# Where TensorE makes the first score tile of an attention unit: before or after the weighting of the partial key tile

**Profiler page.** One profiled execution on the slowest core, in us unless ns is written; L12 is line 12 of the kernel. 1 busy time (PEld: TensorE's weight loads), 2 busy tenths in 40 slices (PEclk: granted clock), 3 DMA queues, 4 the chain that ended last, 5 costly groups with the idle time before them and its releaser, 6 DMA issues.

```text
span 248.0 us, 6602 instructions
## 1 busy us (share of the span) xinstructions
PE 231.4 (93%) x2212; PEld 154.0 (62%) x2212; DVE 216.5 (87%) x504; ACT 162.7 (66%) x305; POOL 93.5 (38%) x120
## 2 busy tenths in 40 slices
PE   7799999789999999999989899879999999999992
PEld 3758344357776677677757577647766656666562
DVE  2687899988999999999999988983889998878786
ACT  2578799558777778877847676654675656565651
POOL 7400000321444323444419533098664931131310
PEclk9799999979999999999999999999999999999999
DMA  6980000085566766657685649554000000100001
GB/s 219 433 357 3 1 1 0 0 143 114 133 147 146 169 137 141 146 127 145 157 144 125 142 102 170 130 121 92 4 0 3 0 0 0 45 0 0 0 1 42
DMA packets 71546, 23.81 MB, mean 96 GB/s; under 512 B 67758, under 2 KB 71015, under 8 KB 71399
## 3 DMA queue, kind: packets, MB, share of 16 engines
q1 hardware_dynamic: 71328, 23.47, 39.3%
q10 hardware_dynamic: 199, 0.09, 0.1%
HBM read 6.26 MB, written 0.52 MB: 27 GB/s over the span
## 4 chain that ended last, share of the span: by engine, by line
DVE 42%; PE 28%; issue 17%; ACT 5%; POOL 2%; DVEq 2%; DMA 1%; ACTq 0%; POOLq 0%
DVE halves L678 14%; DVE w_att L663 9%; DVE x_tok L844 5%; DVE v_lo L821 4%; ACT g_hi L533 4%; PE ps_s L907 3%; PE ps_s L909 3%; PE ps_s L908 3%; PE ps_o L907 2%; PE ps_o L909 2%; PE ps_o L908 2%; PE ps_t L907 2%; PE ps_t L909 2%; PE ps_t L908 2%; POOL halves L297 2%
## 5 line engine op out<-in xcount | busy, mean ns | idle before, releaser
L297 POOL TENSOR_SCALAR halves<-w_att,scaled 128x640 f16<-128x640 f32 x48 | 44.8, 950 | 103.6 <-DVE scaled L672 103.6
L442 ACT ACTIVATE w_att<-w_att,shift 128x589 f32<-128x589 f32 (+1 forms) x64 | 49.9, 781 | 32.2 <-DVE w_att L663 32.1
L678 DVE SCALAR_TENSOR_TENSOR halves<-w_att,scaled,halves 128x640 f16<-128x640 f32 x64 | 58.0, 926 | 1.2 <-POOL halves L297 1.2
L663 DVE TENSOR_SCALAR_CACHE_REDUCE w_att<-ps_s 128x589 f32<-128x589 f32 (+1 forms) x64 | 48.3, 765 | 3.7 <-PE ps_s L909 3.7
L907 PE MATMUL ps_o<-pt,v_hi 128*128 128x128 f16 x256 | 48.0, 222 | 2.6 <-DMA pt<-halves 2.6
L908 PE MATMUL ps_o<-pt,v_hi 128*128 128x128 f16 x256 | 47.7, 221 | 0.0
L909 PE MATMUL ps_o<-pt,v_lo 128*128 128x128 f16 x256 | 47.7, 221 | 0.0
L907 PE MATMUL ps_s<-kv_hi,g_hi 128*128 (+2 forms) x128 | 37.3, 292 | 2.8 <-DVE w_att L663 2.8
L908 PE MATMUL ps_s<-kv_lo,g_hi 128*128 (+2 forms) x128 | 37.3, 291 | 0.0
L528 ACT ACTIVATE v_hi<-ps_s 128x512 f32<-128x512 f32 x36 | 21.5, 597 | 22.0 <-PE ps_s L909 21.9
L909 PE MATMUL ps_s<-kv_hi,g_lo 128*128 (+2 forms) x128 | 31.5, 292 | 0.0
(11 more groups left out here) (168 smaller groups left out, 492.4 us busy)
## 6 DMA issues: line engine op xcount, KB each, us to landing
w_s<-in_w_ffn SPq DMA_DIRECT2D x1, 3456.0 KB, 14.9
pt<-halves SPq DMA_TRANSPOSE x64, 2.8
x_tok<-in_x SPq DMA_DIRECT2D x2, 256.0 KB, 4.1
w_att<-in_wk_t SPq DMA_DIRECT2D x1, 512.0 KB, 4.5
w_att<-in_wq_t SPq DMA_DIRECT2D x1, 512.0 KB, 5.8
w_att<-in_wv_t SPq DMA_DIRECT2D x1, 512.0 KB, 6.5
pt<-in_L_xattn_Wo SPq DMA_DIRECT2D x1, 512.0 KB, 7.4
out<-x_tok SPq DMA_DIRECT2D x1, 256.0 KB, 2.4
```

The costliest lines, as they stand in the source:

```text
L297: pool.tensor_scalar(halves[:, p, t, :, 0, :], probs[:, p, t, :, :], scaled[:, p * QT + t:p * QT + t + 1], 1.0, ALU.mult, ALU.mult).then_i ...
L442: act.activation(e, e, ACT.Exp, scale=-1.0, bias=shift[:, c], accum_out=denom[:, c]).then_inc(exp_done, 1)
L663: dve.tensor_scalar(w_att[:, bass.ds((p * QT + t) * PADDED, KEYS)], ps_s[bank][:, 0:KEYS], -EXP_SCALE, None, ALU.mult, ALU.min, accum_out= ...
L678: dve.scalar_tensor_tensor(halves[:, p, t, :, 1, :], probs[:, p, t, :, :], scaled[:, p * QT + t:p * QT + t + 1], halves[:, p, t, :, 0, :], ...
```

**Starting point.**

| what | value |
|---|---|
| time, median of 3 runs (lowest, highest) | 248.83 us (248.19, 249.76) |
| the profiled execution's own time | 249.82 us |
| its span in the trace | 248.0 us |
| TensorE busy | 231.4 us, 93% |
| VectorE busy | 216.5 us, 87% |
| ScalarE busy | 162.7 us, 66% |
| GpSimd busy | 93.5 us, 38% |
| chain that ended last, by engine | DVE 42%, PE 28%, issue 17%, ACT 5% |

**Reference program.**

```python
def xattn(x, latents):                     # x: media, 77 tokens; latents: 512 tokens; 2 sequences, 8 heads of 128
    xn, ln = layernorm(x), layernorm(latents)
    q = ln @ Wq + bq
    kv = concatenate([xn, ln], axis=1) @ Wkv + bkv          # 512 + 77 = 589 keys
    k, v = split(kv, 2)
    sim = einsum('bhid,bhjd->bhij', q * 128 ** -0.5, k)     # scores
    attn = softmax(sim, axis=-1)
    out = einsum('bhij,bhjd->bhid', attn, v)                # weighting
    return out.reshape(b, 512, 1024) @ Wo + bo

x = x + tanh(g_xattn) * xattn(ctx, layernorm(x))
x = x + tanh(g_ffn) * moe(layernorm(x))   # 8 experts (top 2 of them weighted in) and one shared, each silu(x Wg) * (x Wu) Wd
```

**Patch.** The scores of a unit's tile 0 move from the head of a turn to the end of the turn ahead, behind the weighting of query tile 3 and in front of the weighting of the partial key tile. The first of them, for unit 2, stand in front of the loop; turn 13 (the last that had scores) makes none at its end.

```diff
-            def turn(u, p, ahead=True, between=None):
+            def turn(u, p, ahead=True, between=None, more=True):
 
                 for t in range(QT):
-                    if ahead:
+                    if ahead and t > 0:
                         scores(u + 2, t, t % 2, True)
                     if between:
                         between(2 * t)
...
                     if between:
                         between(2 * t + 1)
+                if ahead and more:
+                    scores(u + 3, 0, 0, True)
                 weigh(u, p, QT).then_inc(weighed, 1)
...
+            scores(2, 0, 0, True)
             with pe.Fori(0, PAIRS) as j:
                 for c in range(2):
                     turn(j * 2 + c, c)
...
-            turn(UNITS - 3, 1, between=lambda n: logits(0) if n == 1 else None)
+            turn(UNITS - 3, 1, between=lambda n: logits(0) if n == 1 else None, more=False)
```

**Effect.** The edit cost 0.8% of the run time.

The changed kernel took 251.66 us (median of 16 runs, 249.82 to 254.04) against 249.58 us for the kernel before (16 runs, 248.19 to 250.71): a ratio of 1.008, 95% interval 1.0052 to 1.0107. It is slower by 0.8%, some 2 us.

What follows compares the result with a forecast made beforehand. VectorE was taken to set the loop's pace, busy 19.90 of 20 us, with TensorE as full at 19.96. The swap summed to 0 for all 14 turns, so the forecast was 248.9 us, range 247.7 to 250.4 us.

Steps and rivals of the forecast that it cites:

- The change removes no work and adds none ... So the sum is 0 for all 14 turns: All 14 turns: two TensorE neighbours swap, work ahead of tile 1's scores stays the same, gain 0 us.
- The moved scores were waited for by nobody: Tile 0's scores come 0.65 us earlier, but start at 89.48 and VectorE takes their maximum only at 92.09.
- the maximum of tile 1: Paces a loop turn: at 92.79 it follows its last matmul, begun at 92.55, with almost no room.
- The rival in the prediction: First weighting behind three matmuls, issue runs dry: 0.35 us in each of 8 loop turns, 251.7 us; slower by over 1%: 0.13.

**Why the prediction was wrong.**

The forecast was no change, 248.9 us with a range up to 250.4; the kernel took 251.66 us, 0.8% more than before. Of the 2.8 us between the two, 0.7 are the base: the forecast started from the median of three runs of the kernel before, 248.83 us, and sixteen gave 249.58.

**Main cause.** The change makes TensorE's code five instructions longer ahead of the written-out turns, and with that a 16 KB load of code falls on a DMA transpose that TensorE is about to need. In turn 8 the transpose of query tile 2 lands at 117.66 us in a turn that began at 114.20, TensorE waits 1.34 us, and the turn takes 8.31 us instead of 7.33. This is shown from both sides. With the old order and only four satisfied waits added ahead of everything, the turn took 8.30 us and the kernel was 0.54% slower (0.17 to 0.92%). With the new order and five instructions taken out of the code in front, the turn took 7.33 us and the kernel 249.50 us, a ratio of 1.0004 (0.9968 to 1.0041), where the changed kernel had 251.17 us on the same chip (of what is left with the code put back, more below). For this turn eight traces fall into two groups by code length alone, never by order: four with 7.33 us and four with 8.30 or 8.31.

**The step that failed** is "The change removes no work and adds none ... So the sum is 0 for all 14 turns". The change moves two neighbours and was reckoned as free. That held for the matmuls and not for the code: the page's count went from 6602 to 6622, five register instructions in each of four passes. The prediction reckoned with waits between engines and left out that code itself comes by DMA, beside transposes. In the kernel before, the transpose that matters had landed only 0.32 us before the load; with the longer code it takes 5.0 us instead of 3.6 and costs the turn 0.98 us.

**What held.** The moved scores were waited for by nobody: with the swap in the written-out turns alone, turns 8 to 13 were those of before within 0.01 us, and in the loop turns 3 to 7 took 7.26 to 7.27 us each in both orders. In these loop turns the maximum of tile 1 comes as close behind its last matmul as before.

**The rival in the prediction** (TensorE's issue runs dry at the first weighting, 0.35 us in each loop turn, 251.7 us) gave nearly the measured time by luck and is false: the loop's turns 3 to 7 did not grow at all, and from the start of its first weighting to the transposes of the partial key tile TensorE took 1.05 to 1.09 us in the loop turns 1 to 7 before and 1.06 to 1.11 us after.

**How much is accounted for.** Medians mix two kinds of executions: the mean granted clock was 0.997 or more in some, and 0.990 to 0.993 in most others, which took 1.5 to 2.0 us longer. So like is compared with like, on one chip. At 0.997 or more the kernel before took 248.43 us (median of 7), the changed order with the code put back 249.14 us (7), and the changed kernel 250.42 us (6). At 0.990 to 0.993 they took 249.92 us (12), 250.77 us (4) and 252.27 us (6). The change costs 2.0 to 2.4 us, and putting the code back saves 1.3 to 1.5 of them. Between the traces of these last two kernels turn 8 is 0.98 us, turn 9 0.09 and turn 12 0.30 us, 1.37 us together. The last two come of late transposes as well: TensorE waits 1.01 us for one in turn 9, where it waited for none, and 1.79 us and not 1.27 for one in turn 11. On another chip, at 0.997 or more, the old order with four idle instructions added took 250.07 us (7) against 248.14 us (14): 1.9 us without one score moved.

The 0.7 to 0.9 us that are left with the code put back are hidden in the interval of its ratio of 1.0004. They fit turn 2, which takes 8.04 us there as in the changed kernel, and 7.26 us before: five instructions were taken out in front of the loop, but inside the loop the code still isn't where it was, and a 16 KB load starts 0.67 to 0.85 us behind the reciprocal of turn 1 and not 2.1. TensorE waits 0.42 to 0.51 us for a late transpose there. Two more traces with the swap in the loop had this load too and no such wait, with 7.28 and 7.32 us for turn 2. By this it is a code load again rather than the new place of the scores, and a hit that comes in some executions only, but no run moved that load while it kept the order, so it isn't shown. The 1.21 us of turn 13 came in one of two traces of the changed kernel, also with a late transpose.

**What stays open** is why four or five instructions move the load by 1.6 us, as the loads of turns 9 and 11 moved by less than 0.1 us (5.05 and 5.08 us behind their reciprocal before and after, 2.55 and 2.49). A boundary between two blocks of code that steps over a wait of TensorE would do that. It fits that in the four traces with the later load it begins 0.31 to 0.52 us behind the landing for which TensorE stands at the weighting of tile 2, but no run tested it.

**What to carry to other kernels.**

Where long written-out code runs beside DMA that an engine waits for, look at when the code loads fall (the instruction queue in narrow windows of the DMA view) before a change of a fraction of a per cent is put down to its idea. A cheap test is to keep the change and shift the code by a few idle instructions, and to shift the old kernel likewise; if the time goes with the shift, the change has not been measured yet. A shift in front of a loop doesn't undo one inside it, so look at the loads of both stretches, and compare executions of the same granted clock. And a turn-by-turn table finds a lost microsecond that no average over the stage shows.

**What was not expected of the hardware.**

A code load of 16 KB held up transposes in flight: undisturbed ones landed 2.7 to 2.8 us after issue, the two hit in turn 8 of the kernel after took 5.0 and 4.7 us, and single packets of theirs, 18 ns at the median, took 1.5 us. The Trainium skill, "Runtime: NRT & Kernel Launch", section "Instruction fetch mechanics", says that code comes in blocks of 16 KiB (256 instructions) by a DMA queue of the sequencer, and the trace agrees, with its eleven packets of 16,384 bytes for a code of some 3000 instructions. It calls the cost of crossing a block "mostly hidden"; here one crossing cost 0.98 us, not in TensorE's issue but through the transposes that it delayed.

The granted clock of the first 13 us was 0.87 in some executions and 1.00 in others of these kernels, the kernel before among those at 0.87, and the first reciprocal came at 46.9 to 47.6 us against 45.7 to 45.9 us. That is over a microsecond of scatter that comes with either order.
